# A wait for the landing of every eight of 32 indirect row scatters in a two-layer MoE kernel

**Trace summary.** One profiled execution on the slowest core, in us unless ns is written; L12 is line 12 of the kernel. 1 busy time (PEld: TensorE's weight loads), 2 busy tenths in 40 slices (PEclk: granted clock), 3 DMA queues, 4 the chain that ended last, 5 costly groups with the idle time before them and its releaser, 6 DMA issues. The chain is left out here.

```text
span 1270.9 us, 28490 instructions
## 1 busy us (share of the span) xinstructions
PE 1189.8 (94%) x11141; PEld 882.0 (69%) x11141; DVE 902.1 (71%) x1963; ACT 685.9 (54%) x998; POOL 270.7 (21%) x321
## 2 busy tenths in 40 slices
PE   7999499999999989999999999969997699999998
PEld 5888388899988844344344443348886598898987
DVE  5867048888876787878779786668762348878874
ACT  4555044554544466886867778844552244554453
POOL 3642700211212000000000000016617100322422
PEclk9999689999999999999999999989998799999999
DMA  9603203443413453130444040034006113664622
GB/s 280 191 1 109 100 18 101 156 153 128 133 49 102 67 84 68 27 77 2 84 69 68 2 68 2 2 109 114 18 18 212 47 34 117 149 154 115 149 54 50
DMA packets 144992, 110.58 MB, mean 87 GB/s; under 512 B 73132, under 2 KB 132856, under 8 KB 144888
## 3 DMA queue, kind: packets, MB, share of 16 engines
q1 hardware_dynamic: 135672, 92.27, 27.8%
q0 software_dynamic: 9216, 16.85, 5.8%
HBM read 57.59 MB, written 34.73 MB: 73 GB/s over the span
## 5 line engine op out<-in xcount | busy, mean ns | idle before, releaser
L299 ACT ACTIVATE f_h<-f_up,vecT 128x512 f32<-128x512 f32 x256 | 176.4, 689 | 432.4 <-PE f_up L288 356.4
L1501 ACT ACTIVATE a_probs<-a_S 128x1024 f32<-128x1024 f32 (+3 forms) x320 | 272.9, 900 | 69.3 <-PE a_S L1394 35.0
L309 DVE TENSOR_TENSOR f_h_lo<-f_h,f_h_hi 128x512 fp32r<-128x512 f32 x256 | 176.3, 691 | 184.8 <-ACT f_h_hi L299 160.3
L1684 DVE TENSOR_TENSOR a_probs<-a_probs 128x2048 f32<-128x2048 f32 (+2 forms) x78 | 147.5, 1891 | 40.9 <-ACT a_probs L1501 39.0
L299 ACT ACTIVATE f_h_hi<-f_up,vecT 128x512 fp32r<-128x512 f32 x256 | 174.7, 682 | 0.0
L320 PE MATMUL f_down<-f_w_hi,f_h_hi 128*128 128x256 f32 x512 | 147.0, 287 | 10.4 <-issue 9.7
L322 PE MATMUL f_down<-f_w_hi,f_h_lo 128*128 128x256 f32 x512 | 146.6, 286 | 10.5 <-issue 10.5
L321 PE MATMUL f_down<-f_w_lo,f_h_hi 128*128 128x256 f32 x512 | 146.7, 287 | 8.9 <-issue 8.9
L320 PE MATMUL f_down<-f_ew_hi,f_h_hi 128*128 128x256 f32 x512 | 143.5, 280 | 3.3 <-DVE f_h_lo L309 3.3
L1411 PE MATMUL a_cx<-a_probs,a_V 128*32 128x512 f32 (+3 forms) x1280 | 144.7, 528 | 0.4 <-DVE a_dd L1662 0.4
L321 PE MATMUL f_down<-f_ew_lo,f_h_hi 128*128 128x256 f32 x512 | 142.9, 279 | 0.0
(11 more groups left out here) (199 smaller groups left out, 2229.0 us busy)
## 6 DMA issues: line engine op xcount, KB each, us to landing
f_aT_all<-in_L_ffn_inter_w SPq DMA_DIRECT2D x32, 512.0 KB, 4.1
f_aT_all<-in_L_ffn_output_w SPq DMA_DIRECT2D x32, 512.0 KB, 5.0
slots_in<-f_zeros SPq DMA_DIRECT2D x16, 516.0 KB, 12.9
f_aT_all<-slots_in SPq DMA_DIRECT2D x16, 516.0 KB, 4.6
out<-x_all SPq DMA_DIRECT2D x9, 512.0 KB
x_all<-in_L_attn_x SPq DMA_DIRECT2D x8, 512.0 KB, 8.8
moe_rows<-f_zeros SPq DMA_DIRECT2D x8, 512.0 KB, 8.2
a_moe<-moe_rows SPq DMA_DIRECT2D x6, 512.0 KB, 4.8
```

What stands on the lines that cost most here:

```text
L299: i = self.nc.scalar.activation(to, self.up_ps[k % UP_BANKS][:], ACT.Gelu_apprx_tanh, bias=bias)
L309: nc.vector.tensor_tensor(lo, h, hi, ALU.subtract).then_inc(self.h_split, 1)
L1501: nc.scalar.activation(probs[:, q % P_RING, hp * 2:hp * 2 + 2, lo:CH], S[hp][:, :, lo:CH], ACT.Exp).then_inc(exp_done[hp], 1)
L1684: v.tensor_tensor(total, total, probs[:, (q + 1) % P_RING, :, lo:CH], ALU.add).then_inc(s["summed"], 1)
```

**Starting point.**

| what | value |
|---|---|
| time, median of 3 runs | 1273.45 us (1272.33 to 1274.23) |
| the profiled execution's own time | 1272.88 us |
| its span in the trace | 1270.9 us |
| PE busy | 1189.8 us, 94% |
| PEld (weight loads) busy | 882.0 us, 69% |
| DVE busy | 902.1 us, 71% |
| ACT busy | 685.9 us, 54% |
| POOL busy | 270.7 us, 21% |
| mean DMA rate | 87 GB/s |

**Task.**

```python
def ffn(x, ...):                                   # x: 4096 x 256
    a = layer_norm(x) * nw + nb
    gates = softmax(a @ wg)                        # 8 experts
    e = argmax(gates); loc = running count of tokens per expert
    keep = loc < 512
    dispatched[e, loc] = a                         # only where keep
    h = gelu(dispatched @ inter_w + inter_b)       # 256 -> 1024, per expert
    moe = gate * (h @ output_w + output_b)         # back at the token's row
    r = gelu(a @ res_inter_w + res_inter_b) @ res_output_w + res_output_b
    c = softmax(a @ res_coef)
    return r * c[0] + moe * c[1] + x

x = x + 0.5 * ffn(layernorm(x))
x = x + attention(layernorm(x))
x = x + 0.5 * ffn(layernorm(x))
```

**Change tried.** Ahead of scatters 8, 16 and 24 of the 32, GpSimd waits until all the scatters issued so far have landed (`TT` is 4, so `2 * TT` is 8). This is done in both layers. Nothing else differs: the same 32 scatters with the same rows and addresses in the same order.

```diff
@@ -564,6 +564,8 @@
         pool.wait_ge(s["scatter_ready"], 1)
         pool.wait_ge(s["zeroed"], 16 * (TOKENS // CH))
         for t in range(NT):
+            if t and t % (2 * TT) == 0:
+                pool.wait_ge(s["scattered"], 16 * t)
             nc.gpsimd.indirect_dma_start(
                 out=slots_in, out_offset=bass.IndirectOffsetOnAxis(ap=scatter_at[:, t:t + 1], axis=0),
                 in_=y_all[:, t, :], in_offset=None).then_inc(s["scattered"], 16)
```

**Effect.** The edit saved 3.5% of the run time.

The changed kernel takes 1228.58 us (median of 8 runs, 1226.62 to 1229.87) against 1272.68 us for the kernel before, timed beside it (8 runs). The ratio is 0.9653, with a 95% interval of 0.9643 to 0.9664: faster by 3.5%. The spans of the two traces are 1270.9 and 1227.5 us, 43.4 us apart. (In the 40 slices of the page before, the dip of layer 1 is a 7 in the 31st slice and the 6 in the 32nd, 985 to 1017 us.)

What follows compares the result with a forecast made beforehand. TensorE was taken to bound the dense chunks beside the scatters. From 1273.4 us, removing the stops saves 51 and layer 0's later scatters give back 5, for 1228 us, range 1218 to 1284.

Steps and rivals of the forecast that it cites:

- The stop is what is at stake: TensorE nearly still late in both layers' scatter streams: 25.3 us lost in layer 0, about 51 us in all.
- The stop comes from the unbroken stream of scatters, not from missing data: Dense chunks beside scatters: instructions trickle with no data seeming to be missing, 5 matmuls from 140 to 145 us.
- Something fills up or runs dry first, and a drain sets it back: Late in each scatter stream something fills or runs dry, recovering once scatters end; about 51 us at stake.
- It takes a drain: In the scatter stream, a drain after each eight (10.1 us of issue) should keep the stop from setting in.
- The cost, about 5 us in layer 0 and none in layer 1: Three drains a layer, 2 us each, delay rows to near 168.5 us against 163.5; layer 1 has slack.
- The sum, 1273.4 - 51 + 5 = 1228 us: Whole kernel: time before, less both layers' stops, plus about 5 us given back in layer 0.
- The other side: Both layers: engines slowed while scatters are under way, six 2 us drains lengthen the stops; 1285 us; slower 0.26.
- only the mean pace counts: Rival in the experiments, scatter streams: mean pace matters, not gaps; evenly thinned, 1225 to 1235 us; no chance given.

**Why the prediction was right.**

The main cause, outright: in the kernel before, GpSimd issued 32 indirect DMAs a layer without a pause, one every 1.30 us, and after some 15 of them TensorE and ScalarE nearly stopped issuing instructions until the scatters were over. That cost 25.7 us in layer 0 and 26.0 us in layer 1, on TensorE's path. The wait ahead of every eighth scatter breaks the stream before it gets that far: from 125 to 160 us the trace has 220 matmuls after the change and 82 before, and the time fell from 1272.68 to 1228.58 us.

- **The stop is what is at stake, about 51 us.** This was read from the lengths of chunks in the trace before (49.0 us for one that should take 23.7, and the like in layer 1). Right: the two chunks became 23.3 and 22.8 us, 51.7 us gained.
- **The stop comes from the unbroken stream of scatters, not from missing data.** Right, and shown from several sides. With 8 bytes written per row in place of 1032 the kernel took 1271.88 us, with DMA engines 0.02 busy. With a quarter of the rows in each scatter of layer 0 and half in layer 1 it took 1279.67 us. Both kept their stops, and in both, as in the kernel before, TensorE's first pause without a named wait came after 13 to 15 scatters in either layer. So it goes with the number of scatters issued, not with their data or rows. Whether the issue itself does it or the landing that follows each was not told apart.
- **Something fills up or runs dry first, and a drain sets it back.** Right in what is seen, not shown as a mechanism. With a single drain ahead of scatter 8 in layer 0 (and of scatter 16 in layer 1), layer 0 ran on at full rate until some 10 scatters later and then stopped, for a loss of 16.9 us; the kernel took 1253.06 us.
- **It takes a drain.** The change waits for landings, and the prediction thought of the scatters as being drained. That is more than needed: with GpSimd merely busy elsewhere for 0.5 us (layer 0) or up to 1.8 us (layer 1) ahead of every eighth scatter, with no wait, the kernel took 1230.93 us.
- **The cost, about 5 us in layer 0 and none in layer 1.** Right in size, with two errors of opposite sign in it. The three drains of 2 us were to end the stream of layer 0 at 162.5 us; it ended at 164.1, because the drains cost only 1.6 us each beyond the usual idle time, but the scatters themselves took longer, 2.8 us in all, which the prediction had left out. The rows were to be back at 168.5 us, and VectorE read them at 169.96. The chunk ran 5.4 us longer, in which a lower clock has a part that was not forecast: TensorE stood idle for 4.30 us, and its granted clock was 0.87 on average from 168 to 195 us, where it had been 1.00. In layer 1, where one more dense chunk stands in between, the chunk concerned was only 0.5 us longer, although one drain there, beside the weight loads, had GpSimd idle for 5.56 us.
- **Left out of the sum:** 2.4 us of small losses elsewhere, 1.7 of them in the attention. So 51.7 - 5.4 - 0.5 - 2.4 = 43.4 us, the difference of the two spans.
- **The sum, 1273.4 - 51 + 5 = 1228 us.** As it stands it adds up to 1227.4. It forecast 46 us saved, and the spans differ by 43.4; the medians differ by 44.1, from a time before that is 0.7 us lower. So the terms were right to within some 3 us, and that forecast and measured time lie within 0.6 us of each other is luck.
- **The other side: engines slowed for as long as scatters are under way, so that drains only lengthen the stops, for 1285 us.** Wrong: TensorE ran at full rate beside some 15 scatters before the change, and beside nearly all of them after it.

One rival was that only the mean pace counts. With small memsets between all scatters, and the same mean paces (1.42 and 1.54 us) as when GpSimd was kept busy ahead of every eighth scatter, the kernel took 1243.70 us: the chunks beside the scatters were still 5.8 and about 10 us too long, while with that pace in bursts and gaps the one of layer 1 was not. So slowing the stream down helps, and pauses seem to help more. This is less than proof against a store that each issue fills by the same amount, because the pace isn't set by the kernel alone: scatters took up to 1.69 us beside working engines, and 0.96 in the stop.

What stays open is what it is that fills up, and why it holds up instruction issue on other engines. The runs rule out the rows' data and the number of rows, and show that the wait for landings isn't needed; they don't name the resource. Two candidates can be checked in the traces. The first is the DMA engines' backlog. From 125 to 160 us of the kernel before, in which the stop lies, the scatters' queue (q0) moved 1248 packets, 48 for each of 26 scatters: the 25 that GpSimd worked on in that time and the one before them. So in layer 0 no scatters piled up there. The second is that TensorE ran out of instructions because their transfer was held up. The two DMA queues for instructions (q8 and q14) moved none in that stretch before the change, and one block each after it; before the change their next blocks come between 163 and 170 us:

```profile
q0 software_dynamic: 1248, 3.44, 27.5%
...
q8 instruction: 1, 0.02, 0.3%
...
q8 instruction: 1, 0.02, 0.9%
```

(Queue, kind: packets, MB, share of the 16 DMA engines; first the kernel before and then the one after, both from 125 to 160 us, last the kernel before from 163 to 170 us.) But TensorE was issuing matmul after matmul again from 160.6 us, before those blocks. In layer 1 the stop likewise ended near 998 us, with no block between 980 and 1005 us. So neither stop ended because instructions arrived, as far as these queues show. Last, every kernel here was looked at with the profiler recording it, so that the recording has a part in the stop isn't ruled out.

**What to carry to other kernels.**

Look for stretches in which an engine is neither busy nor waiting for anything that the trace names, at a pace of an instruction every microsecond or two: here that was worth 3.5%, and it was caused by an engine that was itself off the critical path. Where GpSimd issues a long run of indirect DMAs beside other work, try to break the run (here every eight was enough, and one break a layer was not), by a wait or by other GpSimd work, and check from the trace how late the last landing may come. A time at which the first reader needs the data bounds how much may be given away: in layer 0 the later end of the scatters cost 5.4 of the 25.7 us.

**What the runs showed of the hardware that was not expected.**

In this kernel a stream of indirect DMAs issued by GpSimd nearly stopped the issue of instructions on engines that have nothing to do with it: from 145 to 150 us TensorE issued 3 matmuls, against 29 after the change. In the stop, TensorE's matmuls in the kernel before come one by one, with nothing named that they wait for (start, duration, work, idle before):

```profile
146.58 0.58 PE L288 MATMUL f_up<-f_x_lo,f_w_hi 128*128 128x512 f32 x1 [0.82 <-issue]
147.99 0.37 PE L320 MATMUL f_down<-f_w_hi,f_h_hi 128*128 128x256 f32 x1 [0.82 <-issue]
150.08 0.37 PE L321 MATMUL f_down<-f_w_lo,f_h_hi 128*128 128x256 f32 x1 [1.72 <-issue]
151.48 0.37 PE L322 MATMUL f_down<-f_w_hi,f_h_lo 128*128 128x256 f32 x1 [1.03 <-issue]
...
157.77 0.37 PE L322 MATMUL f_down<-f_w_hi,f_h_lo 128*128 128x256 f32 x1 [2.21 <-issue]
159.18 0.37 PE L320 MATMUL f_down<-f_w_hi,f_h_hi 128*128 128x256 f32 x1 [1.03 <-issue]
159.87 0.37 PE L321 MATMUL f_down<-f_w_lo,f_h_hi 128*128 128x256 f32 x1 [0.33 <-issue]
160.57 0.37 PE L322 MATMUL f_down<-f_w_hi,f_h_lo 128*128 128x256 f32 x1 [0.33 <-issue]
```

The starts of the first four are 1.41, 2.09 and 1.40 us apart, close to whole multiples of 0.70 us, where they are about 0.12 us apart at full rate. The stop outlasts the stream by a little: the last scatter of layer 0 was issued by 156.5 us, and the matmuls after it came 1.41, 0.69 and 0.70 us apart before they followed one another again from 160.57 us. While TensorE did so little, its granted clock fell from 1.00 to 0.50 (the lower of its two levels, 1.2 of 2.4 GHz) and was back at 1.00 in the stretch from 168 us.

The Trainium skill, in "SBUF — State Buffer", "Who interferes with whom", knows one contention between engines there, that of VectorE and GpSimd for a shared pair of ports, and holds that a DMA never contends with a compute engine. This stop isn't that contention: it hit TensorE and ScalarE, and GpSimd itself went on at 0.96 us a scatter.
